# Edge features of four tiles turned in one transpose, and multiplied by a block-diagonal weight matrix

**Trace summary.** The page is one execution under the profiler, slowest core; times in us unless marked ns, Lnnn a source line. Parts: engine busy times, 40 slices in busy tenths (PEclk is TensorE's granted clock), DMA queues, the critical chain, the costliest instruction groups (busy, mean ns, idle before and its releaser), DMA issues. The chain is left out here.

```text
span 27970.5 us, 575283 instructions
## 1 busy us (share of the span) xinstructions
PE 18336.9 (66%) x134976; PEld 14867.1 (53%) x134977; DVE 13579.2 (49%) x41019; ACT 10666.8 (38%) x25498; POOL 18493.2 (66%) x19694
## 2 busy tenths in 40 slices
PE   3003777899477787544333477777777777777777
PEld 1001444688222377533333467667667667677677
DVE  5113777422699855322222355455455455455455
ACT  0002444322133355433333344444444444444444
POOL 2776555300277777777777677777777777777777
PEclk7555555555699866555555699899999899899899
DMA  4114111122211344311211222222222222222222
GB/s 160 34 34 39 36 36 36 60 88 88 44 29 29 55 126 126 81 26 26 26 26 26 42 69 69 66 69 69 66 69 69 65 69 69 65 69 69 66 69 64
DMA packets 2650500, 1695.78 MB, mean 61 GB/s; under 512 B 1550291, under 2 KB 2217989, under 8 KB 2648199
## 3 DMA queue, kind: packets, MB, share of 16 engines
q1 hardware_dynamic: 1704488, 1021.63, 15.2%
q0 software_dynamic: 608864, 447.24, 8.2%
q10 hardware_dynamic: 335616, 213.32, 2.6%
HBM read 1222.03 MB, written 458.55 MB: 60 GB/s over the span
## 5 line engine op out<-in xcount | busy, mean ns | idle before, releaser
L2445 POOL DMA_INDIRECT e_got<-round_table,e_ring x9384 | 8964.3, 955 | 3009.0 <-issue 2809.3
L2694 DVE SCALAR_TENSOR_TENSOR e_spread<-e_ring,e_nodes,e_got 128x128 f32 x18816 | 5557.0, 352 | 5615.6 <-SPq L2411 2880.5
L2576 PE MATMUL e_outer_ps<-e_ring,e_spread 128*128 x37632 | 5670.3, 298 | 2763.5 <-DVE e_spread L2694 2682.1
L2576 PEld LDWEIGHTS e_outer_ps<-e_ring,e_spread 128*128 128x128 f32 x37632 | 4997.9, 207 | 3314.3 <-issue 3312.3
L2478 ACT ACTIVATE e_outer<-e_outer_ps 128x516 f32<-128x516 f32 x4704 | 2824.1, 600 | 6482.8 <-PE e_outer_ps L2576 6370.8
L985 POOL DMA_INDIRECT g_got<-second_table,g_index x3232 | 3085.6, 955 | 931.6 <-issue 738.3
L2239 PE MATMUL g_sums<-g_load,g_hot 128*128 128x64 f32 x6464 | 1566.8, 424 | 2507.0 <-DVEq L2278 2485.6
L2587 PE MATMUL e_turn_ps<-ident,e_outer 128*128 128x128 f32 x18816 | 3029.5, 287 | 0.0
L2239 PEld LDWEIGHTS g_sums<-g_load,g_hot 128*128 128x128 f32 x6464 | 1438.5, 327 | 2634.6 <-issue 2599.6
L2489 ACT ACTIVATE e_turned<-e_turn_ps 128x512 f32<-128x512 f32 x4704 | 2787.5, 593 | 71.8 <-PE e_turn_ps L2587 62.9
L2587 PEld LDWEIGHTS e_turn_ps<-ident,e_outer 128*128 128x128 f32 x18816 | 2399.3, 150 | 0.4
(11 more groups left out here) (422 smaller groups left out, 26366.6 us busy)
## 6 DMA issues: line engine op xcount, KB each, us to landing
e_ring<-edges_by_node SPq DMA_DIRECT2D x2346, 272.0 KB
e_got<-round_table,e_ring POOLq DMA_INDIRECT x9384
edge_hidden<-h_hidden ACTq DMA_DIRECT2D x404, 256.0 KB
a_inner<-edge_hidden SPq DMA_DIRECT2D x404, 256.0 KB
h_row<-edges_by_dst SPq DMA_DIRECT2D x404, 132.0 KB, 2.1
g_got<-second_table,g_index POOLq DMA_INDIRECT x3232
x_row<-edges_by_src SPq DMA_DIRECT2D x404, 106.0 KB, 2.0
edges_by_dst<-pad ACTq DMA_DIRECT2D x3, 13200.0 KB, 80.9
```

The source lines that it names most:

```text
L2445: g_.indirect_dma_start(got[:, u, :], None, k.round_table, bass.IndirectOffsetOnAxis(ap=index, axis=0)).then_inc(landed[q], 16)
L2576: last = t_.matmul(outer_ps[:, to:to + FULL], spread[n % 4][:, x, :], ring[:, bass.ds(at[x], 1), 0:FULL].rearrange("p a f -> p (a f)"), st ...
L2694: last = v.scalar_tensor_tensor(spread[n % 4][:, x, :].rearrange("p (j i) -> p j i", j=NEAR), ends.unsqueeze(2).to_broadcast(wide), nodes[ ...
```

**Timings so far.**

| what | value |
|---|---|
| time, median of 3 runs | 28010.33 us (28005.85 to 28017.78) |
| profiled execution, its own time | 27972.34 us |
| span of the profile | 27970.5 us |
| first and last Relu of the loop (h_hidden) | start at 5283.8 and 7097.4 us |
| rounds of the loop | 404 |
| TensorE, whole span | 66% busy |
| GpSimd, whole span | 66% busy |
| mean granted TensorE clock, whole span | 0.749 |

**Reference program.**

```python
D, EH = 32, 128
eh  = relu(e_feat @ en1_w.T + en1_b)           # [200000, 32] -> [200000, 128]; the change is here
w_e = (eh @ en2_w.T + en2_b).reshape(-1, D, D) # used in six rounds of message passing later
```

```python
agg = segment_sum(msg, targets, num_segments=n_atoms)   # then @ W + b; here the products are summed
x   = x + out
```

**Change tried.** The features of four tiles (128 edges x 4 x 32 values) are first copied by GpSimd into one 128x128 buffer, `packed`. One transpose turns them into 128 rows, 32 for each tile. One matmul multiplies them by `en1_four`, a 128x512 matrix that is zero but for the 32x128 weights four times on its diagonal, so that the result is again 128x512. The bias has no row any more: VectorE adds it while it moves the result from PSUM to SBUF, and ScalarE applies the Relu there in place. VectorE adds the bias of round c-1 after the one-hot matrices of round c. ScalarE's copy of the turned features is 128x128 instead of 32x512. The wait of `sum_up` for the load of its rows is now written out, since `flip` no longer has it. Before the loop, five small transfers fill `en1_four` and the bias.

```diff
@@ -208,7 +208,6 @@
                 load(k.w2out[:, n, :], a[f"L2_gnn_W2{s}"])
                 load(k.b2out[:, n, :], spread(a[f"L2_gnn_b2{s}"]))
             load(k.lin_b[:, :], spread(a["L3_gnn_lin0_b"]))
-            load(k.en1[D:D + 1, :], a["L3_gnn_en1_b"].rearrange("(a f) -> a f", a=1))
             for j in range(NEAR):
                 load(k.en2_b[j * D:(j + 1) * D, :], a["L3_gnn_en2_b"].rearrange("(i o) -> i o", o=D))
             load(k.conv_b[:, :], column(a["L3_gnn_conv_bias"]))
@@ -1026,7 +1025,7 @@
 
 
 
-def harmonic_layer(k):
+def harmonic_layer(k, a):
 
 
     nc, s = k.nc, 1
@@ -1037,21 +1036,30 @@
         row = [sb(f"h_row{q}", [P, U, ROW_D]) for q in range(Q)]
         hot = [sb(f"h_hot{q}", [P, U, P]) for q in range(Q)]
         hidden = [sb(f"h_hidden{q}", [P, U * EH]) for q in range(Q)]
-        turned = [sb(f"h_turned{h}", [D + 1, U * P]) for h in range(2)]
+        turned = [sb(f"h_turned{h}", [P, P]) for h in range(2)]
+        en1_four, en1_b = sb("h_en1_four", [P, U, EH]), sb("h_en1_b", [P, EH])
         big, small = sb("ln_big1", [P, k.NB, D]), sb("ln_small1", [P, 2, k.NB])
         sums = pb("h_sums", [P, 2048])
-        turned_ps = [pb(f"h_turned_ps{h}", [D, U * P]) for h in range(2)]
+        turned_ps = [pb(f"h_turned_ps{h}", [P, 512]) for h in range(2)]
         hidden_ps = [pb(f"h_hidden_ps{h}", [P, U * P]) for h in range(2)]
         loaded = [sem(f"h_loaded{q}") for q in range(Q)]
         stored = [sem(f"h_stored{q}") for q in range(Q)]
         free, made, read, flipped, flat = sem("h_free"), sem("h_made"), sem("h_read"), sem("h_flipped"), sem("h_flat")
-        hidden_done, hidden_made, ones_set = sem("h_hid_done"), sem("h_hid_made"), sem("h_ones_set")
+        hidden_done, hidden_made, biased = sem("h_hid_done"), sem("h_hid_made"), sem("h_biased")
+        blank, placed, bias_in = sem("h_blank"), sem("h_placed"), sem("h_bias_in")
+        gathered, started = sem("h_gathered"), sem("h_started")
+        packed = [sb(f"h_packed{h}", [P, U * D]) for h in range(2)]
         steps, squares_summed, scaled = sem("h_steps"), sem("squares_summed1"), sem("scaled1")
         rows = k.edges[s][0:P * k.NT, :].rearrange("(p t) w -> p t w", p=P)
         block = ctx.enter_context(nc.Block())
 
         @block.sync
         def _(sp):
+            sp.wait_ge(blank, 1)
+            for u in range(U):
+                sp.dma_start(en1_four[u * D:(u + 1) * D, u, :], k.en1[:, :]).then_inc(placed, 16)
+            sp.dma_start(en1_b[:, :], spread(a["L3_gnn_en1_b"])).then_inc(bias_in, 16)
+
             def turn(i):
                 for q in range(Q):
                     c = i * Q + q
@@ -1061,18 +1069,29 @@
 
             each_turn(sp, 0, k.TURNS, turn)
 
+        @block.gpsimd
+        def _(pool):
+            def turn(i):
+                for q in range(Q):
+                    pool.wait_ge(loaded[q], 16 * i + 16)
+                    pool.wait_ge(flipped, i * Q + (q + 1))
+                    pool.sem_inc(started, 1)
+                    nc.gpsimd.tensor_copy(packed[q % 2][:, :].rearrange("p (u f) -> p u f", u=U),
+                                          row[q][:, :, M_A32:M_A32 + D]).then_inc(gathered, 1)
+
+            each_turn(pool, 0, k.TURNS, turn)
+
         @block.scalar
         def _(act):
             def flatten(i, q):
                 c = i * Q + q
-                act.wait_ge(flipped, c + 1)
-                nc.scalar.activation(turned[q % 2][0:D, :], turned_ps[q % 2][:, :], ACT.Copy).then_inc(flat, 1)
+                act.wait_ge(flipped, c + 3)
+                nc.scalar.activation(turned[q % 2][:, :], turned_ps[q % 2][:, 0:P], ACT.Copy).then_inc(flat, 1)
 
             def rectify(i, q):
                 c = i * Q + q
-                act.wait_ge(hidden_done, c + 1)
-                act.wait_ge(stored[q], 16 * i + 16)
-                nc.scalar.activation(hidden[q][:, :], hidden_ps[q % 2][:, :], ACT.Relu).then_inc(hidden_made, 1)
+                act.wait_ge(biased, c + 3)
+                nc.scalar.activation(hidden[q][:, :], hidden[q][:, :], ACT.Relu).then_inc(hidden_made, 1)
                 act.wait_ge(hidden_made, c + 3)
                 act.dma_start(k.hid_dram[:, bass.ds(c * (U * EH), U * EH)], hidden[q][:, :]).then_inc(stored[q], 16)
 
@@ -1096,23 +1115,20 @@
         @block.tensor
         def _(pe):
             def flip(i, q):
-                pe.wait_ge(loaded[q], 16 * i + 16)
+                pe.wait_ge(gathered, i * Q + (q + 1))
                 pe.wait_ge(flat, i * Q + (q + 1))
-                for u in range(U):
-                    last = nc.tensor.transpose(turned_ps[q % 2][:, u * P:(u + 1) * P], row[q][:, u, M_A32:M_A32 + D], k.ident[:, :])
-                last.then_inc(flipped, 1)
+                nc.tensor.transpose(turned_ps[q % 2][:, 0:P], packed[q % 2][:, :], k.ident[:, :]).then_inc(flipped, 1)
 
             def hide(i, q):
                 pe.wait_ge(flat, i * Q + (q + 3))
-                pe.wait_ge(hidden_made, i * Q + (q + 1))
-                for u in range(U):
-                    last = nc.tensor.matmul(hidden_ps[q % 2][:, u * EH:(u + 1) * EH], turned[q % 2][:, u * P:(u + 1) * P],
-                                            k.en1[:, :], start=True, stop=True)
-                last.then_inc(hidden_done, 1)
+                pe.wait_ge(biased, i * Q + (q + 1))
+                nc.tensor.matmul(hidden_ps[q % 2][:, :], turned[q % 2][:, :], en1_four[:, :, :].rearrange("p u f -> p (u f)"),
+                                 start=True, stop=True).then_inc(hidden_done, 1)
 
             def sum_up(i, q):
                 c = i * Q + q
                 at = blocks_of(k, pe, s, c)
+                pe.wait_ge(loaded[q], 16 * i + 16)
                 pe.wait_ge(made, c + 1)
                 for u in range(U):
                     last = nc.tensor.matmul(sums[:, bass.ds(at[u] * D, D)], hot[q][:, u, :], row[q][:, u, M_MSG:M_MSG + D],
@@ -1127,8 +1143,9 @@
                     hide(i, q)
 
             pe.sem_inc(free, Q)
+            pe.sem_inc(flipped, 2)
             zero_psum(k, sums, 4, steps)
-            pe.wait_ge(ones_set, 2)
+            pe.wait_ge(placed, 16 * U)
             flip(0, 0)
             each_turn(pe, 0, k.TURNS - 1, turn)
             turn(k.TURNS - 1, last=True)
@@ -1136,11 +1153,19 @@
         @block.vector
         def _(dve):
             v = nc.vector
-            for h in range(2):
-                v.memset(turned[h][D:D + 1, :], 1.0).then_inc(ones_set, 1)
+            v.memset(en1_four[:, :, :], 0.0).then_inc(blank, 1)
             dve.sem_inc(read, Q)
-
-            def turn(i):
+            dve.sem_inc(biased, 2)
+            dve.wait_ge(bias_in, 16)
+            bias = en1_b[:, :].unsqueeze(1).to_broadcast([P, U, EH])
+            by_tile = lambda tile: tile[:, :].rearrange("p (u f) -> p u f", u=U)
+
+            def add_bias(q, chunks, rounds):
+                dve.wait_ge(hidden_done, chunks)
+                dve.wait_ge(stored[q], 16 * rounds)
+                v.tensor_tensor(by_tile(hidden[q]), by_tile(hidden_ps[q % 2]), bias, ALU.add).then_inc(biased, 1)
+
+            def turn(i, first=False):
                 for q in range(Q):
                     c = i * Q + q
                     at = bass.ds(c * U, U)
@@ -1151,8 +1176,14 @@
                     last.then_inc(made, 1)
                     v.tensor_copy(k.other[s][:, at], row[q][:, :, M_SRC])
                     v.tensor_scalar(k.neglo[s][:, at], row[q][:, :, M_DLO], -1.0, None, ALU.mult).then_inc(read, 1)
-
-            each_turn(dve, 0, k.TURNS, turn)
+                    if q:
+                        add_bias(q - 1, c, i + 1)
+                    elif not first:
+                        add_bias(Q - 1, c, i)
+
+            turn(0, first=True)
+            each_turn(dve, 1, k.TURNS, turn)
+            add_bias(Q - 1, k.TURNS * Q, k.TURNS)
             dve.wait_ge(free, k.TURNS * Q + Q)
             step = Steps(dve, steps, 1)
             step(v.tensor_tensor(k.X[:, :, :], k.X[:, :, :], sums[:, 0:k.NB * D].rearrange("p (b f) -> p b f", f=D), ALU.add))
@@ -2810,7 +2841,7 @@
         k.wa, k.w1, k.fcb, k.b1 = sb("wa", [P, NEAR, 2 * HEADS]), sb("w1", [P, D]), sb("fcb", [P, 1]), sb("b1", [P, D])
         k.w2in, k.b2in = sb("w2in", [P, 2, 128]), sb("b2in", [128, 2])
         k.w2out, k.b2out = sb("w2out", [128, 2, D]), sb("b2out", [P, 2, D])
-        k.lin, k.lin_b, k.en1 = sb("lin", [P, NEAR, D]), sb("lin_b", [P, D]), sb("en1", [D + 1, EH])
+        k.lin, k.lin_b, k.en1 = sb("lin", [P, NEAR, D]), sb("lin_b", [P, D]), sb("en1", [D, EH])
         k.w2, k.en2_b, k.conv_b = sb("w2", [EH, D * D]), sb("en2_b", [P, D]), sb("conv_b", [D, 1])
         k.of_near, k.fold = sb("of_near", [P, NEAR]), sb("fold", [P, D])
         k.rgru, k.gate_b = sb("rgru", [2 * D + 1, 4 * D]), sb("gate_b", [P, 4 * D])
@@ -2850,7 +2881,7 @@
             k.inner = [sb(f"a_inner{q}", [P, U, EROW]) for q in range(Q)]
             k.spare = (1, 1, 1, 1, 3, 2)
             message_layer(k)
```

(2 more changed lines are left out.)

**Forecast.** TensorE was taken to bound the loop at clock 0.50, a round 4.52 us. With the clock risen, a round of 2.55 us saves 404 x 1.95 = about 790 us: 27225 us, between 27080 and 27740.

**Effect.** The edit saved 1.3% of the run time.

| | before | changed |
|---|---|---|
| time, median | 28008.55 us (28005.85 to 28017.78) | 27646.85 us (27644.9 to 27648.11) |
| span of the profile | 27970.5 us | 27645.4 us |
| Relu of the first and of the last round start at | 5283.8 and 7097.4 us | 5290.7 and 6752.1 us |
| one round (their distance / 403) | 4.500 us | 3.626 us |
| granted clock inside the loop | 0.50 | 0.50 |

The ratio is 0.987, 95% interval [0.9853, 0.9887]: 361.7 us less. The loop gives 404 x (4.500 - 3.626) = 353 us of it. (The profiled execution of the kernel before, 27972.34 us, was faster than its median, so the two spans differ by less.) The forecast was 785 us less.

A forecast was written before the change was run, and what follows sets the result against it.

The forecast's parts named there:

- I expect the clock to rise for most of the loop: Changed loop, TensorE: 128x512 multiplication on all 128 rows lifts the clock from 0.50; round 2.55 us, about 790 us less.
- At the same clock a round is 3.9 us: Changed loop at clock 0.50: sums 1.90, transpose 0.25, multiplication 1.75 us; gain about 250 us, or 27760 us.
- sheds only the small gaps and loads: Loop's multiplication: same columns in two passes of 512 for eight of 128; 2.00 us becomes about 1.75.
- the feared slowing: Longer chain with two buffers a step: a slow GpSimd copy making a round 4.9 us gives 28170 us; slower: 0.02.
- the floor of the other engines: VectorE in the loop: one-hots and small copies about 1.1, bias add 0.68 us, and handovers; 2.55 us taken a round.

**Why the prediction missed the size.**

The direction was right and the size was not: 785 us less were forecast, 361.7 were measured. The time lies near the slow end of the stated range, the end that stood for a clock staying at 0.50.

**The main cause of what was measured.** TensorE sets the pace of the loop before and after, at a granted clock of 0.50 (1.2 GHz), and the change takes 0.87 us of the 4.50 us that it needs for a round of four tiles: 404 rounds x 0.874 = 353 us. (Two single rounds in the traces differ by 0.89, which the next numbers split.) Most of it is the transposes. From the first transpose to the first matmul of the sums it was 0.83 us with four transposes of 128x32, and is 0.22 with one of 128x128. The other 0.28 is at the sums (1.69 to 1.57) and at the multiplication (2.00 to 1.84).

**"I expect the clock to rise for most of the loop": wrong, and the step that failed.** The prediction took the new multiplication, 128x512 on all 128 rows, to bring the loop from 0.50 to 1.00, as in an attention loop of the same kernel whose matmuls have that form. This carried 535 of the 785 us forecast (27760 against 27225). The clock was 0.50 in all of the window from 5300 to 6700 us, and the 128x512 matmuls took 1131 ns each, not the 0.62 us of those in the attention loop. The reason given was that the loop fed only 33 rows of the array in its multiplication. That reason is refuted: the kernel before ran at 1.00, 756 us faster, with its multiplication on 33 rows left as it was, when only its message sums were changed (operands exchanged, fixed places in PSUM). What goes with the clock of 0.50 is in the sums, which the change does not touch. In the changed kernel it was 1.00 without the sums (1113 us below before), with their operands exchanged (954 below), with 128 columns streamed for 32 (1066 below), and with the very same loads and streams of 32 columns, when the products went to fixed places in PSUM and not to a place taken from a register (1053 below). It was 0.50 when four such places a round came from registers again, now following the loop's counter, without any read of block numbers (359 below), and with one read and one such place a round (367 below). Filling the zeros of the block-diagonal matrix did nothing (0.50). So it is neither the zeros, nor the rows, nor the narrow streams, and the read is not needed for it: in all six kernels with a register-given place in PSUM the loop ran at 0.50 but for its first rounds, in all five without one at 1.00. (Those runs do not form the sums by node; they price the clock, some 690 us beyond the change, and are no versions of the kernel.)

The misreading was to compare the changed instruction with its like in another loop. The attention loop's row showed 128x512 matmuls at 1.00, but it did not hold the other half of this loop's round.

The Trainium skill, on the page "TensorE: Matmul & The Clock Gate" (Part 1), says that half rate is the default and that "activity releases the throttle". The two levels are what the windows of this loop show once it runs steadily. The profile's busy time did not foretell which: TensorE was busy for 1400 of 1400 us at 0.50, and without the sums for 280 of 400 us at 1.00.

**"At the same clock a round is 3.9 us": right in kind, too small in size.** It was 3.63, so the gain at an unchanged clock was 0.89 us in the timeline and not 0.6. Three of four transposes were worth 0.61, not 0.37: from the first transpose to the first load of the sums it was 0.62 us with four, and is 0.01 with one, where 0.25 was forecast. And the sums were taken as unchanged, at 1.90 from their first load on; they became 0.12 shorter, though nothing of theirs changed but their neighbours.

**That the multiplication "sheds only the small gaps and loads", streamed as two passes of 512 columns for eight of 128: a saving came, but not by merging.** It was 0.16 us where 0.25 was forecast. Cut into four matmuls of 128 columns again, on all 128 rows, the kernel took 27630.38 us, a round 3.626 us in both: no difference. Eight loads in place of two added nothing to the round. The 0.16 us came with the move from 33 rows to the 128x128 form of the other instructions. That a change of form between neighbouring instructions costs TensorE time is argued, not shown. Two runs at the full clock fit it: both stream the same 2176 columns a round into fixed places, and where the sums loaded 32 columns a round took 2.156 us, where they loaded 128, as all else there, 1.870. The Trainium skill, page "TensorEngine Tiling (Array Packing)", section "Key Properties", says that "Changing tiling mode (not just tile) drains the TensorE"; the 0.29 us agrees with it if loads of 32 and of 128 columns are two such modes, which no run shows; those two runs also differ in what is streamed, and no run took the form alone. An estimate from the runs: with the multiplication in four a round was 17 instructions in 3.626 us, 0.213 us each, so three transposes less would be 0.64 of the 0.87 us, and the changes of form some 0.23.

**The rest of the chain: the feared slowing did not come, and the floor of the other engines was set too high.** GpSimd's copy, the feared way to a slower time, took 0.3 to 0.4 us, ahead of its use. For the full clock the prediction set 2.55 us a round for VectorE's work and handovers; with the clock at 1.00 the loop did 1.870 us with the sums in fixed places and 1.765 us without sums, VectorE busy for 93% of the latter. Going by these two, a risen clock would have brought more than the forecast; no run had the full clock with the sums' places as they are.

What stays open: by what mechanism a register-given place goes with the low clock. The matmuls of the kernel with fixed places and of the one with moving places differ by nothing else, but each ran once. The moving places lie in one PSUM bank and overlap in the first 128 rounds; the clock was 0.50 from 5800 to 6700 us too, where they no longer do. Every kernel with such a place has register instructions in TensorE's queue as well, and no run had these, or the read, without the place. A register for an operand in SBUF is not enough: the kernel's last loop streams from such places at 0.94 from 16800 to 17200 us, though TensorE idles for a fifth of that time. And both kernels came into the loop at a high clock that one kept and one lost. So a loop that holds whichever clock its first rounds leave it with is not excluded as part of the cause, though the kernel before was at 1.00 for nearly four rounds and lost it all the same. Nor does a run split the 0.83 us of the four transposes into the transposes and the change of form around them.

**What to carry to other kernels.**

Before counting on a faster TensorE clock, look for what in the whole round goes with the slow one, and leave the suspect out in a run: here it was not the instruction that was changed but the sums beside it, and of those not their shape but, as far as single runs part it, a place in PSUM taken from a register, worth about twice the change. Change one thing at a time even so: four runs agreed with the wrong suspect, because all four had left the register out along with it. At a fixed clock, count the columns that each instruction streams, but none below the 128 that it loads (eight streams of 32 columns took the round of eight of 128 here), and suspect changes of form between neighbours; merging matmuls whose loads are already hidden brings nothing by itself.

**What the runs showed of the hardware.**

- With the sums' products in fixed places of PSUM the granted clock was 1.00 and a round 1.870 us; with their places from registers, all else the same, 0.50 and 3.626 us, TensorE busy for the whole of both windows. Each ran once, and the mechanism is open.
- A loop can lose a clock that it enters with: 1.00 from 5284 to 5288 us in the kernel before, just behind the 128x512 matmuls that clear PSUM, and 0.50 from 5292 us on, TensorE busy throughout. Its rounds started 2.44 us apart while the clock lasted, and 4.5 us apart behind it.
- Streams of 32 and of 128 columns against the same 128x128 loads gave the same round at the full clock, 1.870 us. And eight float32 matmul instructions of 128 columns took the 1.84 us of two of 512 at the clock of 0.50.
- GpSimd copied four strided pieces of 128x32 float32 into one tile in 0.29 to 0.41 us, with nothing else to do.
